# Edge attention: address loads of VectorE moved behind other work, and GpSimd's slot wait made finer

**Trace summary.** The page is one execution under the profiler, slowest core; times in us unless marked ns, Lnnn a source line. Parts: engine busy times, 40 slices in busy tenths (PEclk is TensorE's granted clock), DMA queues, the critical chain, the costliest instruction groups (busy, mean ns, idle before and its releaser), DMA issues. The chain is left out here.

```text
span 7869.2 us, 92000 instructions
## 1 busy us (share of the span) xinstructions
PE 4889.0 (62%) x20272; PEld 3641.9 (46%) x20272; DVE 3709.1 (47%) x10912; ACT 2470.7 (31%) x5104; POOL 5166.0 (66%) x5407
## 2 busy tenths in 40 slices
PE   4644444444444577777777775666666666666399
PEld 3533333333333455555555553444444444444266
DVE  6522222222222233333333334777777777777611
ACT  3533333333332122222222222333333333333111
POOL 0277777777776777777777774766666666666131
PEclk7555555555555567777677776777777777777699
DMA  4332222222222333333333332666666666666220
GB/s 151 84 81 78 81 81 81 78 81 81 78 81 70 87 82 81 82 90 84 82 81 86 89 82 80 192 190 195 193 189 187 192 196 189 190 193 189 76 91 20
DMA packets 588848, 903.65 MB, mean 115 GB/s; under 512 B 170032, under 2 KB 314904, under 8 KB 588054
## 3 DMA queue, kind: packets, MB, share of 16 engines
q0 software_dynamic: 204288, 353.98, 18.7%
q1 hardware_dynamic: 218582, 334.15, 14.0%
q10 hardware_dynamic: 165440, 209.63, 7.8%
HBM read 712.32 MB, written 210.89 MB: 117 GB/s over the span
## 5 line engine op out<-in xcount | busy, mean ns | idle before, releaser
L1653 POOL DMA_INDIRECT att_rows<-ft_rows,edges x1760 | 1707.2, 970 | 848.2 <-issue 489.6
L744 POOL DMA_INDIRECT conv_rows<-table,sources x1760 | 1667.1, 947 | 599.7 <-issue 532.4
L744 POOL DMA_INDIRECT nod_rows<-table,sources x1760 | 1679.9, 954 | 552.3 <-issue 531.2
L1866 PE MATMUL att_pm<-att_rows,att_sel 128*128 128x264 f32 x3520 | 1360.0, 539 | 471.0 <-DVE sums L2007 234.1
L978 PE MATMUL conv_pm<-conv_rows,conv_hot 128*128 128x64 f32 x3520 | 853.4, 424 | 1269.7 <-DVE conv_rows L914 1269.2
L978 PEld LDWEIGHTS conv_pm<-conv_rows,conv_hot 128*128 128x128 f32 x3520 | 783.6, 328 | 1344.3 <-issue 1334.3
L1866 PEld LDWEIGHTS att_pm<-att_rows,att_sel 128*128 128x128 f32 x3520 | 832.7, 261 | 810.9 <-DVE sums L2007 245.9
L1147 PE MATMUL nod_pm<-nod_rows,nod_sel 128*128 128x32 f32 x3520 | 643.1, 338 | 518.0 <-DVE nod_rows L1396 516.7
L1147 PEld LDWEIGHTS nod_pm<-nod_rows,nod_sel 128*128 128x128 f32 x3520 | 625.3, 263 | 607.0 <-DVE nod_rows L1396 560.5
L832 ACT ACTIVATE conv_hot<-iota,edges 128x128 f32<-128x128 f32 x1760 | 537.4, 388 | 1104.8 <-PE conv_pm L978 1079.5
L2007 DVE TENSOR_TENSOR sums<-sums,att_pm 128x264 f32 x1760 | 747.4, 425 | 230.0 <-PE att_pm L1866 148.5
(11 more groups left out here) (386 smaller groups left out, 6551.7 us busy)
## 6 DMA issues: line engine op xcount, KB each, us to landing
selections<-conv_hot ACTq DMA_DIRECT2D x220, 512.0 KB
nod_sel<-selections SPq DMA_DIRECT2D x440, 256.0 KB
att_sel<-selections SPq DMA_DIRECT2D x440, 256.0 KB
att_bc<-places SPq DMA_DIRECT2D x110, 512.0 KB
conv_rows<-table,sources POOLq DMA_INDIRECT x1760, 2.4
nod_rows<-table,sources POOLq DMA_INDIRECT x1760, 2.4
att_rows<-ft_rows,edges POOLq DMA_INDIRECT x1760
ft_rows<-nod_ft ACTq DMA_DIRECT2D x25, 544.0 KB, 4.4
```

What stands on the lines that cost most here:

```text
L744: pool.indirect_dma_start(out=rows[:, k % SLOTS, :], out_offset=None, in_=table, in_offset=bass.IndirectOffsetOnAxis(ap=K.srct[:, k:k + 1] ...
L1653: pool.indirect_dma_start(out=rows[:, k % SLOTS, :], out_offset=None, in_=K.ftd, in_offset=bass.IndirectOffsetOnAxis(ap=sources[:, k:k + 1 ...
L1866: mm(pm[(b * SEGS + s) % LEAD][:, 0:WIDTH], sel[:, s, :], rows[:, slot(i, s), 0:WIDTH], start=True, stop=True).then_inc(mm_done, 1)
```

**Timings so far.**

| | before |
|---|---|
| median of three runs | 7877.46 us (7874.75 to 7879.38) |
| profiled execution, its own time | 7870.97 us |
| span of its profile | 7869.2 us |
| PE busy in the span | 4889.0 us (62%) |
| DVE busy | 3709.1 us (47%) |
| ACT busy | 2470.7 us (31%) |
| POOL busy | 5166.0 us (66%) |
| mean granted TensorE clock | 0.662 |

**Reference program.**

```python
# x: 12500 x 256 float32; src, dst: 212500 edges, sorted by dst; 8 heads of 32
def _L1_gnn_ref(feat, src, dst, W, attn_l, attn_r):
    ft = (feat @ W).reshape(n, H, D)
    a1 = jnp.einsum('nhd,hd->nh', ft, attn_l)
    a2 = jnp.einsum('nhd,hd->nh', ft, attn_r)
    e = jax.nn.leaky_relu(a1[src] + a2[dst], negative_slope=ALPHA)
    m = jax.ops.segment_max(e, dst, num_segments=n)
    ex = jnp.exp(e - m[dst])
    s = jax.ops.segment_sum(ex, dst, num_segments=n)
    alpha = ex / s[dst]
    msg = ft[src] * alpha[:, :, None]
    out = jax.ops.segment_sum(msg, dst, num_segments=n)
    return jax.nn.elu(out.reshape(n, H * D))

x = x + _L0_gnn_ref(_layernorm(x), edge_index, edge_weight, ...)
x = x + _L0_ffn_ref(_layernorm(x)[None], ...)[0]
x = x + _L1_gnn_ref(_layernorm(x), src, dst, L1_gnn_W, L1_gnn_attn_l, L1_gnn_attn_r)
x = x + _L1_ffn_ref(_layernorm(x)[None], ...)[0]
```

**Patch.** On VectorE the address load of a quad ("places") moves: the first quad's goes from ahead of the scans of "whole" to behind them, the second's to behind the weighing of this block's last quad, the third's to behind the weighing of the next block's first quad, the fourth's to behind the weighing of its second. Two quads' addresses are therefore held at a time. On GpSimd the wait for free slots, once per eight gathers for eight slots, becomes one per two gathers for two slots.

```diff
--- before.py
+++ after.py
@@ -1648,8 +1648,8 @@
             for n in range(STEPS // SECT):
                 pool.sem_inc(taken, 1)
                 for k in range(n * SECT, (n + 1) * SECT):
-                    if k >= SLOTS and k % SECT == 0:
-                        pool.wait_ge(mm_done, k - SLOTS + SECT)
+                    if k >= SLOTS and k % 2 == 0:
+                        pool.wait_ge(mm_done, k - SLOTS + 2)
                     pool.indirect_dma_start(out=rows[:, k % SLOTS, :], out_offset=None, in_=K.ftd,
                                             in_offset=bass.IndirectOffsetOnAxis(ap=sources[:, k:k + 1], axis=0)
                                             ).then_inc(gathered[n % SECTS], 16)
@@ -2077,42 +2077,42 @@
                 b = block_of(turn, i)
                 n, m = b + 1, b + 2
                 group, piece = group_at.get(b, (None, None))
-                where = places(b, 0)
                 if more:
                     whole(n)
-                rescale(b, i, where)
-                add(b, 0, where, 0, 2)
+                first = places(b, 0)
+                rescale(b, i, first)
+                add(b, 0, first, 0, 2)
                 weigh(b, i, 3)
+                second = places(b, 1)
                 if more:
                     exponents(n)
-                add(b, 0, where, 2, QUAD)
-                where = places(b, 1)
-                add(b, 1, where, 0, 2)
+                add(b, 0, first, 2, QUAD)
+                add(b, 1, second, 0, 2)
                 if more:
                     weigh(n, i + 1, 0)
-                add(b, 1, where, 2, QUAD)
+                third = places(b, 2)
+                add(b, 1, second, 2, QUAD)
                 if piece == 1:
                     quotients(group)
                 if piece == 3:
                     scales(group)
                 if piece == 4:
                     row_weights(group)
-                where = places(b, 2)
-                add(b, 2, where, 0, 2)
+                add(b, 2, third, 0, 2)
                 if most:
                     local(m)
                 if more:
                     weigh(n, i + 1, 1)
-                add(b, 2, where, 2, QUAD)
-                where = places(b, 3)
+                fourth = places(b, 3)
+                add(b, 2, third, 2, QUAD)
                 if most:
                     along(m)
-                add(b, 3, where, 0, 2)
+                add(b, 3, fourth, 0, 2)
                 if most:
                     joined(m)
                 if more:
                     weigh(n, i + 1, 2)
-                add(b, 3, where, 2, QUAD)
+                add(b, 3, fourth, 2, QUAD)
                 if piece == 1:
                     sums_of_rows(group)
                 if piece == 2:
```

**Estimate beforehand.** VectorE's serial order with TensorE was taken to bound the edge attention, GpSimd following closely: 22.6 - 1.1 - 0.5 = 21.0 us per block, about 165 us less over 108 blocks. Expected 7715 us, 8 times in 10 between 7655 and 7805.

**After the run.** Faster: a run takes 2.9% less time than it did.

The changed kernel takes 7649.9 us, the median of eight runs (7645.3 to 7655.6), against 7877.7 us: a ratio of 0.9711 with a 95% interval of 0.9700 to 0.9722. The profiled execution took 7647.4 us.

What follows compares the result with a forecast made beforehand.

Steps and rivals of the forecast that it cites:

- VectorE's serial order sets the pace, and the kernel gets faster: Edge attention: VectorE's serial order with TensorE sets the 22.6 us block, GpSimd following closely; faster at 0.87.
- The issue gaps ahead of the scan of L1937 and of the adds vanish, 1.1 us: VectorE in edge attention: address-load gaps of 0.68 and 0.40 us per block vanish behind a 1.24 us weighing, about 1.1 us.
- Of 1.3 us that VectorE waits for matmuls, an earlier start of TensorE saves 0.5 us: Edge attention: TensorE's transpose and address work start about 1 us sooner, saving half of VectorE's 1.3 us matmul wait per block.
- GpSimd's stand of 2.6 us shrinks, and its gathers become a floor: GpSimd in edge attention: finer slot waits shrink its 2.6 us wait per block; its 20.0 us of work becomes a floor.
- The last product: Total saving over the edge attention: 1.6 us x 108 blocks, given as about 165 us of 7877.
- The way to the other side: Edge attention: denser gathers grow from 0.97 to 1.2 us, making 24 us per block, about 8025 us; slower at 0.06.

**Why the gain was right in kind and too small in size.**

**The main cause.** Before a quad's adds VectorE loads a packed word into its registers and makes four addresses. Where only a short add runs beside it, VectorE's arithmetic stands about 0.8 us, and it did so at four places in each block of 16 steps. The change put three of the loads behind multiplications of 1.24 us, where they cost nothing that shows; the fourth, the first quad's, went behind two scans, and its gap of 0.81 us stayed. VectorE's idle time fell from 4.89 to 2.75 us per block with no VectorE instruction faster, and the block from 22.56 to 20.42 us, which over 108 blocks is 231 us, against a measured gain of 228. With the finer slot wait, moving only the second and third loads gained 106 us; GpSimd's finer wait is worth another 76 us once VectorE's loads are moved, and nothing without them.

**"VectorE's serial order sets the pace, and the kernel gets faster": right.** With GpSimd's finer wait alone the kernel took 7880 us against 7879, with VectorE's loads alone 7726.

**"The issue gaps ahead of the scan of L1937 and of the adds vanish, 1.1 us": right.** 0.68 + 0.40 = 1.08 us per block went to zero. The gap ahead of the scans of the maxima came back ahead of the rescale, as said, and at 0.81 us for 1.04.

**"Of 1.3 us that VectorE waits for matmuls, an earlier start of TensorE saves 0.5 us": the step that failed, with the wrong mechanism.** The term measured 1.34 - 0.15 = 1.19 us, so it was 0.7 us too small, and with it the forecast of 1.6 us per block where 2.14 were measured. Most of it was no wait for matmuls. VectorE waited for the matmuls and for its own address load; in the profile such a gap bears the name of the last semaphore, and the register work bears none. Three runs show it. With only the second and third loads moved, and nothing moved to start TensorE earlier, the "matmul" wait fell to 0.34 us per block and the kernel gained 106 us. With only the first load moved, so that TensorE started its second quad 0.9 us sooner after the weighing, the gain was 16 us, 0.15 us per block, and a gap of 0.78 us stayed at the same place under the name of VectorE's own add. With all but the first load moved TensorE started as late as before, and the "matmul" wait was still only 0.39 us. So the earlier start of TensorE was worth 0.15 us per block where it was tried without the other loads, and not 0.5. Putting the first load back into the changed kernel costs 34 us, but that run's gathers also took 984 ns for 972, so how much of it is TensorE's start is open.

A sign was there to be read before: of the 129 waits of the adds that the profile puts down to matmuls between 5000 and 7000 us, 88 last 0.77 to 0.79 us and none less, almost the 0.80 and 0.81 us of the gaps called "issue" ahead of the scans. With the loads moved and TensorE as late as before, about three in four of 116 such waits are under 0.4 us.

The Trainium skill's Perfetto Trace Analysis ("Summary: the profiler window per engine type") lists decode and the wait queue among what the profile of a VectorE instruction hides. No run here shows these parts apart; the loads are register instructions, which this profile doesn't count as busy, and they show only as gaps. The Trainium skill's DMA: Bandwidth & Descriptors ("Latency and other measured facts") gives about 600 ns as the floor of a tensor_load. By the rows here the load with its four addresses is an estimated 1.2 us (a gap of 0.78 us behind a last add of 0.43 us); no run shows the load by itself.

**"GpSimd's stand of 2.6 us shrinks, and its gathers become a floor": right, with the floor 0.4 us too low.** I took the 0.28 us of mean issue, but the 0.3 us gap also stands inside the waits that are named by a matmul, so the floor is 16 x 1.277 = 20.4 us and not 20.0. For the same reason its real stand was 2.2 us per block and not 2.6 (255.6 us less 142 gaps of 0.305, in 97.5 blocks). The block ended exactly at 20.4 us. The last product was also off: 1.6 us x 108 blocks is 173 us and not 165. How much the finer wait matters was not forecast as a term of its own: alone it is worth nothing, but without it the VectorE change takes 7726 us and gains 152 of the 228. At 20.4 us of gathers per block every stand of GpSimd counts: with the coarse wait it stands 0.66 us per block, and the block is 21.1 us, 0.7 us longer.

**What bounds the changed kernel** is not GpSimd alone. With a sixteenth of the gathers left out it took 7640.7 us, 9 us less, with overlapping intervals; GpSimd stood 1.1 us of the 1.3 it was spared. VectorE's order and GpSimd's gathers end at the same length, so that the block met the gathers' floor exactly is in part chance. TensorE's matmuls also ran shorter in the changed kernel (510 ns for 539, at a granted clock of 0.79 for 0.73). No run parts this from the rest; the 106 us of the second and third loads came at 0.73 and 533 ns. Which of VectorE's remaining 2.75 us of idle time would count was not tried.

**The way to the other side**, gathers that grow longer when they run denser, did not happen: 972 ns against 971, while the mean DMA share rose from 0.67 to 0.72.

**What to carry to other kernels.**

A wait named after another engine may be the engine's own register work: where a gap keeps one size from block to block, and that size turns up elsewhere as "issue", count it with the address loads. Place such loads behind the longest instructions of the engine, not between short ones. A coarse slot wait that costs nothing while its engine has slack costs its full stand once the rest has become as fast as that engine's floor, so the two changes belong together, and testing the wait alone would have thrown it away.

**What the runs showed of the hardware.**

A gap of 0.30 us precedes each of GpSimd's indirect gathers, and it is the same whether the profile names it issue or a matmul that had ended (224 such waits after the change, none longer than 0.3 us). The semaphore waits at every second gather added nothing to it: 1.277 us from gather to gather with them, 1.276 us in the trace before with the stands left out.

A load of a packed word into VectorE's registers, with the four addresses made from it, mostly leaves a gap of 0.77 to 0.81 us behind an add of 0.43 us, 0.77 to 0.79 us behind a scan of 0.48 us, and none behind a multiplication of 1.24 us.
